# A two-expert FFN, attention and FFN kernel: bias split, eviction of the second product, order of gathers, routing of batch three

**Profiler page.** The page is one execution under the profiler, slowest core; times in us unless marked ns, Lnnn a source line. Parts: engine busy times, 40 slices in busy tenths (PEclk is TensorE's granted clock), DMA queues, the critical chain, the costliest instruction groups (busy, mean ns, idle before and its releaser), DMA issues.

```text
span 416.2 us, 8121 instructions
## 1 busy us (share of the span) xinstructions
PE 280.2 (67%) x2824; PEld 237.0 (57%) x2824; DVE 225.0 (54%) x734; ACT 127.6 (31%) x278; POOL 141.6 (34%) x160
## 2 busy tenths in 40 slices
PE   0764868766849869684976876787788824986800
PEld 0422857655638659574864666675677713984700
DVE  1498627535628335863467362974456823863702
ACT  1363412421315512533124240354125301331200
POOL 4964330336340600051610706006620373033060
PEclk9995669689779957997888868899689955997975
DMA  7963311712161214321124102512118121831211
GB/s 239 317 212 75 74 56 42 127 51 53 50 145 41 57 39 89 46 66 33 50 65 103 48 17 76 106 43 58 53 46 128 52 66 34 167 91 46 70 52 38
DMA packets 60704, 33.49 MB, mean 80 GB/s; under 512 B 35799, under 2 KB 55544, under 8 KB 60666
## 3 DMA queue, kind: packets, MB, share of 16 engines
q1 hardware_dynamic: 55514, 22.48, 24.2%
q0 software_dynamic: 4096, 8.40, 6.9%
q10 hardware_dynamic: 1056, 2.10, 1.5%
HBM read 10.00 MB, written 15.07 MB: 60 GB/s over the span
## 4 chain that ended last, share of the span: by engine, by line
PE 40%; issue 17%; DVE 16%; ACT 7%; another core or an unknown queue 6%; DMA 3%; POOL 2%; POOLq 0%; DVEq 0%; ACTq 0%
PE bank L1064 10%; PE bank L1043 6%; PE bank L1041 6%; PE bank L1042 5%; DVE h_s L807 5%; PE bank L1065 5%; ACT h_s L576 3%; DVE y_sb L815 2%; DVE pairs L823 2%; PE bank L1067 2%; PE bank L1084 1%; POOL w_raw L500 1%; ACT xn L546 1%; DVE res L834 1%
## 5 line engine op out<-in xcount | busy, mean ns | idle before, releaser
L807 DVE SCALAR_TENSOR_TENSOR h_s<-bank,h_s 128x512 f16<-128x512 f32 x120 | 82.4, 687 | 94.2 <-ACT h_s L576 66.1
L576 ACT ACTIVATE h_s<-bank 128x512 f16<-128x512 f32 x120 | 70.5, 593 | 196.6 <-PE bank L1043 114.7
L1064 PE MATMUL bank<-w_s,h_s 128*128 128x256 f16 (+1 forms) x480 | 110.1, 305 | 20.8 <-DVE y_sb L815 11.0
L500 POOL DMA_INDIRECT w_raw<-y_rows,slot_i x64 | 61.0, 953 | 179.3 <-DMA y_rows<-y_sb 162.3
L1041 PE MATMUL bank<-xT,w_s 128*128 128x128 f16 x480 | 104.9, 244 | 14.0 <-issue 12.8
L1043 PE MATMUL bank<-xT,w_s 128*128 128x128 f16 x480 | 105.0, 244 | 10.2 <-issue 10.2
L1042 PE MATMUL bank<-xT,w_s 128*128 128x128 f16 x480 | 104.9, 244 | 9.0 <-issue 9.0
L1065 PE MATMUL bank<-w_s,h_s 128*128 128x128 f16 (+1 forms) x480 | 100.7, 240 | 6.7 <-issue 6.5
L486 POOL DMA_INDIRECT x_rows<-x_s,slot_i x64 | 63.7, 995 | 79.5 <-issue 79.5
L815 DVE TENSOR_REDUCE y_sb<-bank 128x128 f32<-128x256 f32 x120 | 50.3, 419 | 57.4 <-remote 35.6
L1064 PEld LDWEIGHTS bank<-w_s,h_s 128*128 128x128 f16 x480 | 52.9, 110 | 33.3 <-issue 21.4
(11 more groups left out here) (119 smaller groups left out, 267.1 us busy)
## 6 DMA issues: line engine op xcount, KB each, us to landing
y_rows<-y_sb SPq DMA_DIRECT2D x56, 128.0 KB
w_raw<-in_L_ffn_W ACTq DMA_DIRECT2D x2, 1024.0 KB, 8.4
x_rows<-nought SPq DMA_DIRECT2D x2, 960.0 KB, 10.2
res<-in_L_attn_x SPq DMA_DIRECT2D x4, 256.0 KB, 4.1
x_rows<-x_s,slot_i POOLq DMA_INDIRECT x64
w_raw<-y_rows,slot_i POOLq DMA_INDIRECT x64
out<-res SPq DMA_DIRECT2D x4, 256.0 KB, 2.2
y_rows<-y_sb SPq DMA_DIRECT2D x8, 64.0 KB
```

The source lines that it names most:

```text
L500: g.indirect_dma_start(back[:, b, c, t, :], None, y_rows[u], bass.IndirectOffsetOnAxis(ap=slot_i[:, l, c, b * TB + t:b * TB + t + 1], axis ...
L576: s.activation(h_s[:, q % 3, 0, :], up_ps[q % 3][:, :], ACT.Relu).then_inc(e_hi, 1)
L807: v.scalar_tensor_tensor(out=h_s[:, q % 3, 1, :], in0=up_ps[q % 3][:, :], scalar=0.0, in1=h_s[:, q % 3, 0, :], op0=ALU.max, op1=ALU.subtra ...
L1064: mm(o[:, 0:2 * D], h_s[:, q % 3, 0, c * P:(c + 1) * P], w, start=(c == 0), stop=False, skip_group_check=True)
```

**Timings so far.**

| what | value |
|---|---|
| median of 3 runs | 415.57 us |
| the profiled execution's own time | 417.98 us |
| its span | 416.2 us |
| granted TensorE clock, mean | 0.82 |
| TensorE (PE) busy | 280.2 us (67%) |
| VectorE (DVE) busy | 225.0 us (54%) |
| GpSimd (POOL) busy | 141.6 us (34%) |
| ScalarE (ACT) busy | 127.6 us (31%) |
| chain that ended last | PE 40%, issue 17%, DVE 16%, ACT 7%, unknown queue 6% |

**Computes.**

```python
def _L0_ffn_ref(x, ...):
    logits = flat_x @ W_router + b_router
    top_vals, top_idx = jax.lax.top_k(logits, 2)
    # router_weights: softmax over the two chosen
    for e in range(8):
        h = relu(flat_x @ W1[e] + b1[e])
        y = h @ W2[e] + b2[e]
        final_output += y * (router_weights[:, e] * expert_mask)[:, None]

def _L0_attn_ref(x, ...):
    q, k, v = split(x @ Wqkv + bqkv)      # q and k divided by their norms
    out = q * sum(k * v, over tokens)
    return out @ Wout + bout

x = x + 0.5 * ffn(layernorm(x))
x = x + attn(layernorm(x))
x = x + 0.5 * ffn(layernorm(x))
```

**Change tried.** The split of the two expert biases into halves leaves GpSimd: ScalarE makes the high halves at tick 9, VectorE the low halves after the slots of the first unit. The second product's weights are stored as two separate halves; instead of one 256-column and one 128-column matmul per chunk there are three of 128 columns into one 128-column sum. ScalarE copies that sum out instead of VectorE, which reduced two halves. In the second layer a unit's gathers come no earlier in GpSimd's order than the scatters of the unit two further on. The routing of the third batch starts at tick 25 instead of 30, its choice at 38 instead of 46. The router's fold on VectorE goes behind the first scale step.

```diff
-    route0 = {0: 0, 1: 16, 2: 30, 3: 49}
-    pick = {0: 10, 1: 26, 2: 46, 3: 65}
+    route0 = {0: 0, 1: 16, 2: 25, 3: 49}
+    pick = {0: 10, 1: 26, 2: 38, 3: 65}
...
+    fetch = {u: begin[u] + 2 * tiles[u] + 5 for u in range(U)}
+    for u in range(units_in[0], U - 2):
+        fetch[u] = max(fetch[u], pick[u + 2] + PICK_WIDE["scatter"] + 1)
...
-            final[b] = max(begin[u] + 2 * tiles[u] + 4 + GAP + 8 * n, spread + 2, final[b - 1] + 5 if b else 0)
+            final[b] = max(fetch[u] + GAP - 1 + 8 * n, spread + 2, final[b - 1] + 5 if b else 0)
...
-        w2_s = [sb(f"w2_s{c}", [P, E * 2 * D], F16) for c in range(CH)]
+        w2_s = [[sb(f"w2_s{h}{c}", [P, E * D], F16) for c in range(CH)] for h in range(2)]
...
 # GpSimd
-            split_biases()
             for n in range(TICKS):
                 for u in pick_due(n, "scatter"):
                     scatter(u)
                 for u in range(U):
-                    if n == begin[u] + 2 * tiles[u] + 5:
+                    if n == fetch[u]:
                         gather(u)
...
 # ScalarE
+            def biases_hi():
+                act.wait_ge(b1_in, 16)
+                s.activation(b1_s[0][:, :], b1_raw[:, :], ACT.Copy, scale=W1_SCALE).then_inc(b1_hi, 1)
+                act.wait_ge(b2_in, 32)
+                act.wait_ge(consts, 17)
+                s.activation(b2_s[0:33, :], b2_raw[0:33, :], ACT.Copy, scale=16.0).then_inc(b2_hi, 1)
...
+            def expert_out(u, j):
+                q = first[u] + j
+                act.wait_ge(e_down, q + 1)
+                if j == 0 and u >= 2:
+                    act.wait_ge(y_st[u - 2], 16 * stores(u - 2))
+                s.activation(y_sb[u % 2][:, j, :], down_ps[q % 2][:, 0:D], ACT.Copy).then_inc(e_y, 1)
...
+                if n == 9:
+                    biases_hi()
...
                 if n in up_at:
                     hidden(*up_at[n])
+                if n in down_at:
+                    expert_out(*down_at[n])
...
 # VectorE
+            def biases_lo():
+                dve.wait_ge(b1_hi, 1)
+                v.scalar_tensor_tensor(out=b1_s[1][:, :], in0=b1_raw[:, :], scalar=W1_SCALE, in1=b1_s[0][:, :],
+                                       op0=ALU.mult, op1=ALU.subtract).then_inc(b1_lo, 1)
+                dve.wait_ge(b2_hi, 1)
+                v.scalar_tensor_tensor(out=b2_s[32:33, :], in0=b2_raw[32:33, :], scalar=16.0, in1=b2_s[32:33, :],
+                                       op0=ALU.mult, op1=ALU.subtract).then_inc(b2_ok, 1)
...
-            def expert_out(u, j):
-                q = first[u] + j
-                dve.wait_ge(e_down, q + 1)
-                if u >= 2:
-                    dve.wait_ge(y_st[u - 2], 16 * stores(u - 2))
-                v.tensor_reduce(y_sb[u % 2][:, j, :], down_ps[q % 2][:, 0:2 * D].rearrange("p (h d) -> p d h", h=2), AX_X, ALU.add).then_inc(e_y, 1)
...
+                for l, b in route_due(n, "scale"):
+                    route_scale(l, b)
                     if l == 0 and b == 0:
                         fold_router()
-                for l, b in route_due(n, "scale"):
-                    route_scale(l, b)
...
+                if n == pick[0] + PICK_CLOSE["slots"]:
+                    biases_lo()
...
 # TensorE, product_down
                 if q < 2:
                     pe.wait_ge(w1_lo, 4 + q)
-                    pe.wait_ge(e_lo, q + 1)
                 else:
-
                     pe.wait_ge(e_y, q - 1)
-                    if u and j < AHEAD and begin[u] > begin[u - 1] + 2 * tiles[u - 1]:
-                        pe.wait_ge(e_lo, q + 1)
+                pe.wait_ge(e_lo, q + 1)
                 e = expert(u, j)
                 o = down_ps[q % 2]
                 for c in range(CH):
-                    w = w2_s[c][:, bass.ds(2 * e, 2 * D)]
-                    mm(o[:, 0:2 * D], h_s[:, q % 3, 0, c * P:(c + 1) * P], w, start=(c == 0), stop=False, skip_group_check=True)
-                    mm(o[:, 0:D], h_s[:, q % 3, 1, c * P:(c + 1) * P], w2_s[c][:, bass.ds(2 * e, D)], start=False, stop=False,
-                       skip_group_check=True)
+                    hi, lo = (h_s[:, q % 3, h, c * P:(c + 1) * P] for h in range(2))
+                    w_hi, w_lo = (w2_s[h][c][:, bass.ds(e, D)] for h in range(2))
+                    mm(o[:, 0:D], hi, w_hi, start=(c == 0), stop=False, skip_group_check=True)
+                    mm(o[:, 0:D], hi, w_lo, start=False, stop=False, skip_group_check=True)
+                    mm(o[:, 0:D], lo, w_hi, start=False, stop=False, skip_group_check=True)
                 mm(o[:, 0:D], pick2[:, :], b2_s[:, bass.ds(e, D)], start=False, stop=True, skip_group_check=True).then_inc(e_down, 1)
```

More of the change, by code:

```diff
@@ L456, in _ @@
             g.memset(pick2[32:33, :], W1_SCALE * W2_SCALE / 16.0).then_inc(consts, 1)
[L458 to L473, removed]
             def scatter(u):
@@ L530, in weight_down_hi @@
                 es = slice(g * HALF, (g + 1) * HALF)
-                s.activation(w2_s[c][:, :].rearrange("p (e h d) -> p e h d", e=E, h=2)[:, es, 0, :], w2_raw[:, es, c, :],
+                s.activation(w2_s[0][c][:, :].rearrange("p (e d) -> p e d", e=E)[:, es, :], w2_raw[:, es, c, :],
                              ACT.Copy, scale=W2_SCALE).then_inc(w2_hi, 1)
@@ L695, in weight_down_lo @@
                 dve.wait_ge(w2_hi, g * CH + c + 1)
-                hi, lo = (w2_s[c][:, :].rearrange("p (e h d) -> p e h d", e=E, h=2)[:, es, h, :] for h in range(2))
+                hi, lo = (w2_s[h][c][:, :].rearrange("p (e d) -> p e d", e=E)[:, es, :] for h in range(2))
                 v.scalar_tensor_tensor(out=lo, in0=w2_raw[:, es, c, :], scalar=W2_SCALE, in1=hi,
@@ L953, in _ @@
                     residual(*up_at[n])
-                if n in down_at:
-                    expert_out(*down_at[n])
         @block.tensor
```

**Outcome.** Slower: a run takes 1.9% more time than it did.

The kernel after takes 423.75 us (median of 10 runs, 421.78 to 425.43), the kernel before 416.09 us on the same chip (10 runs, 414.32 to 423.61). The ratio is 1.0192, with an interval of 1.0166 to 1.0217: slower by about 8 us. Runs that a disturbance had lengthened are left out of every ratio in this document, which is why a ratio and the two medians beside it can differ by a little. The profiled execution took 422.27 us, its span is 420.5 us; that is 4.3 us over the span of before, so it is on the fast side of the runs of after.

The account below looks back on a forecast made before the run. Bounds: the opening routing chain, TensorE's tile pace, and how GpSimd's indirect transfers meet them. 415.6 - 3 - 7 + 4 + 2 = 411.6, rounded up to 412.5 us for ScalarE's in-order waits; range 403 to 422.

Parts of the forecast that it names:

- The extra matmuls: Second product, 9 to 13 matmuls a tile: supply-limited stretches in indirect-transfer bursts get through fewer tiles, +4 us over some 14 bursts.
- the full-microsecond case: Second product: the four extra matmuls cost a full microsecond in each burst of indirect transfers, +14 us.
- its sentence on the other side: Strongest opposing way: extra matmuls +14, closed gap 4, against gains of 10, ending near 423 us; slower given 0.30.
- The eviction on ScalarE: Second product: VectorE loses 50.3 us of evictions, for which TensorE waited 11.0 us; ScalarE has room but is in order, -7.
- The opening: Routing chain to the first slots: VectorE, slowed by GpSimd's bias split, has about 3.3 us excess; taken as -3 us.
- the earlier routing of the third batch: Batch three's routing, started earlier, only moves its burst of indirect transfers: 0 us.
- The gathers behind the scatters: Putting the gather right behind the scatter closes the 2.5 us gap between the two at 293 us: +2 us.

**Why the prediction was wrong.**

The forecast was 412.5 us, faster by 3 us; measured were 423.75 us, slower by about 8. **The main cause of the slower time is the number of TensorE instructions in the second product: 13 matmuls a tile instead of 9, for the same 1,664 columns.** With only that change made to the kernel before, by splitting each 256-column matmul in two, it took 430.68 us against 418.02. With the old second product put back into the kernel after, the time fell from 423.75 to 418.09 us.

Each part against its forecast, in us (positive is slower). The last column goes by the ratios to the kernel before, each measured on the same occasion, and is the better one where the two part; each ratio is uncertain by 2 to 4 us:

| part | forecast | by medians | by ratios |
|---|---|---|---|
| biases, router fold and routing, alone | -3 | -8.5 | -7.3 |
| extra matmuls alone, in the kernel before | +4 | +12.7 | +14.7 |
| whole second product (matmuls and eviction), gathers in the old order | -7 + 4 | +12.5 | +14.1 |
| gathers behind scatters, with the old second product | +2 | +5.7 and +7.0 | +6.9 and +8.8 |
| gathers behind scatters, with the new second product | +2 | +0.2 | +1.2 |

The two pairs are the move made alone in the kernel before, and made on top of biases, fold and routing.

**The extra matmuls, forecast as 4 us lost over some 14 bursts: this step failed, by its size.** Alone they cost 12.7 us by the medians, 14.7 by the ratio. A burst is a run of 8 or 16 indirect transfers of GpSimd, and during most of one TensorE crawls: it waits for no engine that the profile shows, with pauses of 0.4 to 1.8 us before single matmuls. The forecast named this mechanism and put the full-microsecond case, 14 us, into its sentence on the other side, but took a third of it as likeliest without a row for it. Two things were sized wrongly.

First, what TensorE gets during a burst is nearly a fixed number of matmuls, of 128 columns or 256. From the start of a burst to 1.5 us behind it the trace of before has 67 to 82 recorded matmuls, at each of 13 bursts; with the split alone there are 65 to 88. A burst so gets through some 3.3 tiles of 21 matmuls, or 2.8 of 25. The half tile between them is worth 0.7 us at the pace outside (a tile took 1.39 us at 387 us), some 9 us over 13 bursts. That is an estimate from these rows; the trace of before and the diff were enough to make it, and it is somewhat high, since by tile the bursts of the kernel with the split alone cost 7 to 8 us. By tile the loss is uneven, from 2.2 us at one burst to nothing at others: in the burst of 180 to 190 us the kernel before waits 6.4 us for ScalarE, with the split alone it crawls instead and waits 2.6, and no time is lost. In the kernel with the split alone TensorE's waits for "issue" came to 71.8 us against 55.9; in the kernel with biases, fold and routing alone they were 64.1 us, and with the new second product on top 75.0.

Second, the forecast had no loss outside the bursts, and there is one. In many tiles none is to be seen: at full clock both forms of the second product take the same time, 0.71 us in before (364.36 to 365.07) and 0.72 after. But where a tile's expert is read from a register it often takes about 1.05 us, with gaps of some 0.06 us between matmuls, clock full and no burst near:

```profile
367.46 0.22 PE L1068 MATMUL bank<-w_s,h_s 128*128 128x128 f16 x1
...
368.13 0.22 PE L1071 MATMUL bank<-b_s,pick 128*128 128x128 f16 x1
368.18 0.22 PE L1046 MATMUL bank<-xT,w_s 128*128 128x128 f16 x1
...
393.48 0.22 PE L1068 MATMUL bank<-w_s,h_s 128*128 x1
393.60 0.22 PE L1069 MATMUL bank<-w_s,h_s 128*128 x1
...
394.52 0.23 PE L1046 MATMUL bank<-xT,w_s 128*128 128x128 f16 x1
```

(Timeline of the kernel after: a second product with a fixed expert, 0.72 us to the next tile's first matmul, and one with an expert from a register, 1.04 us.) The kernel before took 0.72 us for the same register tiles. With the split alone this is some 4 us of the loss. It comes with four instructions more for each such tile that are neither matmul nor weight load (9,305 instructions against 8,121, 960 of them matmuls and loads); whether they or the matmuls take the time is not shown.

**The eviction on ScalarE, forecast as 7 us gained: little or nothing of it is seen.** TensorE's 11.0 us of waits for the eviction fell to 0.2, but they fell to 4.8 in the kernel with the split alone too, whose eviction is unchanged: a TensorE that crawls longer waits less for others. The second product's whole change cost 12.5 us (411.07 to 423.57), as much as the extra matmuls alone in the kernel before, so the narrower sum and ScalarE together leave no gain to be seen, though the ratios are too rough to rule out one of a few us. With the same narrow sum copied out by VectorE the kernel took 427.72 us, 4.0 us slower by the medians and 1.5 by the ratios. The forecast took a wait to be a gain of its full length.

**The opening, forecast as 3 us gained: right in kind, too small.** With only biases, router fold and routing changed the kernel took 411.07 us against 419.52, a ratio of 0.9826. The first scatter starts 6.9 us earlier (18.66 for 25.57 us), for two reasons, which the rows of before show:

```profile
9.47 0.17 DVE L679 TENSOR_TENSOR wr<-wr,wr_top 128x8 f32<-128x8 f32 x1 [3.58 <-DMA wr_top<-in_L_ffn_W_router]
...
15.44 0.19 DVE L734 TENSOR_TENSOR lg<-bank,b_r 128x32 f32<-128x32 f32 x1 [2.37 <-PE bank L993]
...
14.91 2.12 POOL L465 TENSOR_TENSOR b_s<-b_raw,b_s 4x1024 f16<-4x1024 f32 x1
...
21.15 2.12 POOL L472 TENSOR_TENSOR b_s<-b_raw,b_s 1x1024 f16<-1x1024 f32 x1
```

VectorE's operations are no longer held up beside GpSimd's arithmetic on the biases: the comparison that took 1.12 us takes 0.19, the sum that took 1.85 takes 0.17. Both ended with GpSimd's two subtractions, at 17.07 and 23.29 us against 17.03 and 23.27. That is the 3 us which the forecast counted. The Trainium skill, page "SBUF — State Buffer", section "SBUF: two separate sides", says that VectorE and GpSimd share a pair of ports under an exclusive lock, which an operation of VectorE with two inputs in SBUF may have to wait for; these two rows agree. Of the others of the kind between them, beside GpSimd's operations with one input, most took 0.19 us and one 0.72. The other 3.8 us come from a line of the diff that the forecast passed over: the router's fold, which waits for its weights until 9.47 us, stood ahead of the layer norm's scale on VectorE and now stands behind it, so that the logits are read at 11.63 us instead of 15.44. This is read from the rows; the fold was not moved alone.

Of the 6.9 us only 4.0 reach the first product (38.23 for 42.19 us), since TensorE's fixed order has the counting of the second unit ahead of it, and that waits for VectorE until 38.1 us. In the kernel with these parts alone the lead is 3.2 us at the first tile, 5.2 to 5.4 from the fourth unit on and 5.8 in the last two. What the earlier routing of the third batch gains for itself was not run alone; the forecast had it at nothing.

**The gathers behind the scatters, forecast as 2 us lost: 6 to 9 with the old second product, about nothing with the new one.** With only that move made, the kernel before went from 418.02 to 423.75 us. The forecast saw the 2.5 us pause between gathers and scatters close, but not that two bursts become one. Windows of TensorE alone, from the start of a burst to 1.5 us behind it (stretch, length, busy with matmuls, clock, DMA share, GB/s); the first two are of the kernel before, the third of the kernel after:

```profile
283.20:294.50 11.30, 5.68 (x79) 0.98 0.23 59
295.50:307.00 11.50, 10.42 (x75) 0.62 0.18 57
...
285.50:307.00 21.50, 10.62 (x90) 0.64 0.20 56
```

Apart, the two bursts let 154 recorded matmuls through; joined, at the same place in the kernel, 90. In the kernel before with the move alone it is 82. Yet taken back in the full kernel the move gave nothing clear (423.57 against 423.75 us). The same holds for the product: without the move it costs 12.5 us (411.07 to 423.57), with it 5.7 (418.09 to 423.75); by the ratios 14 and 6.5. So the two losses share much of their time; which burst gives back is not settled by these runs.

The sum by the ratios: 7.3 us gained by biases, fold and routing, 15.3 us lost by product and gathers together, which makes the 8 us. With the gathers left in place the new second product alone would still have made the kernel slower than before (423.57 us, a ratio of 1.0163 with an interval from 1.0066); with the old product the gathers' move only used up the gain (418.09 us, 1.0037).

Why TensorE gets few instructions during GpSimd's bursts is not shown. Whole packets on the instruction queue do not mark the ends of a crawl: before had none between 324 and 348 us, with the crawl from 333 to 349, but the crawl of after at 293 to 308 us ended ahead of the next packet at 310.

**What to carry to other kernels.**

Where "issue" stands among an engine's largest waits, price a change by the instructions that it adds, not by columns or bytes: two matmuls of 128 columns can cost the same as one of 256 at full pace, and far more where instructions are the limit. Look for the stretches in which the engine crawls, count the instructions that get through one (here 67 to 82 matmuls a burst), and divide by those of a tile before and after. Keep bursts of indirect transfers apart: two that were joined let through little more than one (90 matmuls against 154 apart). Look also at full pace outside them, at the tiles that differ from the rest, as those with an address from a register did here. Two losses that fall into the same stretch do not add up, so undo each alone and both together before one is blamed from a trace; a wait that disappears is not yet time gained; and read the small moves in a diff as well, since an operation put behind another freed 3.8 us here.

**What the runs showed of the hardware.**

- During a run of indirect transfers by GpSimd TensorE gets a nearly fixed number of matmuls: from its start to 1.5 us behind it 67 to 82 recorded ones in before, whether the run was 8 transfers in 10 us or 16 in 20 us, and 62 to 90 in after. In the crawl itself there were 18 recorded matmuls in 16 us in before and 23 in 15 us in after, against 78 in 5 us outside, with pauses of 0.4 to 1.8 us.
- At full clock 9 matmuls (256 and 128 columns) and 13 (128 each) with 1,664 columns took 0.71 and 0.72 us; with the weights' address from a register the 13 often took 1.04 to 1.07 us, the 9 still 0.72.
- A 128x128 sum in PSUM is copied out in 276 ns by ScalarE and 285 ns by VectorE; reducing two such halves took VectorE 419 ns.
- Two of VectorE's small operations were drawn out to 1.12 and 1.85 us, against 0.17 to 0.19, and ended with the subtractions of two inputs that GpSimd worked on. Beside indirect transfers they were not: the same comparison took 0.20 us at 88.0 us in after, while a gather ran.
